# Attention steps ahead of whole convolutions, copies in smaller groups, and an earlier direct product

### What does this kernel compute?

```python
# layer 0, then layer 1; x is (16, 256, 64, 64)
x = x + L0(_gn(x), ...)
x = x + L1(_gn(x), ...)

def _L1_conv_ref(x, w_qkv, w_dw, w_pw, w_proj, ...):
    qkv = _conv1x1(x, w_qkv)                                  # 256 -> 768 channels
    dw = conv_general_dilated(qkv, w_dw, padding=2, ...)      # 5x5, one filter per channel
    dwg = dw.reshape(B, G, 768 // G, H, W)
    agg = jnp.einsum('goi,bgihw->bgohw', w_pw, dwg).reshape(B, 768, H, W)
    ms = jnp.concatenate([qkv, agg], axis=1)
    t = ms.reshape(B, HEADS_EFF, 3 * DIM, hw).transpose(0, 1, 3, 2)
    q = jax.nn.relu(t[..., :DIM])
    k = jax.nn.relu(t[..., DIM:2 * DIM])
    v = jnp.pad(t[..., 2 * DIM:], ..., constant_values=1.0)   # a column of ones
    kv = jnp.einsum('bhnd,bhne->bhde', k, v)
    out = jnp.einsum('bhnd,bhde->bhne', q, kv)
    out = out[..., :-1] / (out[..., -1:] + ATT_EPS)
    proj = _conv1x1(out, w_proj)                              # 512 -> 256 channels
    return proj * inv[None, :, None, None] + (bn_beta - bn_mean * inv)[None, :, None, None]
```

### What was edited?

Attention steps of the first three quads move to even slots, which are ahead of a whole convolution, and some of them to later ones. A convolution is now split 10 and 5 terms, so that the first part reads the high half of `CT` only; it signals the end of each part, and the load of each half waits for its own. There are four loads of half the size per convolution. The four copies are split around the eviction of the values, and those of the first two convolutions are spread over the direct units. In `finish` the direct product of chunk 2 stands ahead of the loop, and denominators and direct products follow the output product of a chunk instead of leading it. `project_first` starts on the high halves. On GpSimd the zeroing of `QKV`'s edges stands behind the normalisation of layer 1 instead of ahead of it. A gather of quads 0 and 1 moves one convolution later in the DMA queue. The diff leaves out declarations, the moved block where it is deleted, and waits that follow it.

```diff
--- before.py
+++ after.py
@@ -63,7 +64,7 @@
 STEPS = PAIRS * CONVS // 2
 RING = 4
 CWR = 4
-FIRST = 8
+FIRST = 2 * TAPS
 QR4 = 4
 LATE = {TY * j: NC // 2 + j for j in range(NC // 2)}
 WS = 1024.0
...
@@ -377,16 +380,21 @@
         def slot_steps(s):
 
             steps = []
-            for q in range(QUADS):
-                steps += {5: [("trans", q, 0)], 6: [("trans", q, 1), ("kv", q, 0)], 7: [("kv", q, 1)], 8: [("sel", q, 0)],
-                          9: [("den", q, 0), ("p", q, 0)], 10: [("den", q, 1)]}.get(s - 2 * TY * q, [])
+            late = {0: (12, 10, 14), 1: (12, 10, 14), 2: (10, 9, 11)}
+            for q in range(QUADS - 1):
+                den0, sel, den1 = late[q]
+                steps += {5: [("trans", q, 0)], 6: [("trans", q, 1)], 8: [("kv", q, 0), ("kv", q, 1)], sel: [("sel", q, 0)],
+                          den0: [("den", q, 0), ("p", q, 0)], den1: [("den", q, 1)]}.get(s - 2 * TY * q, [])
+            q = QUADS - 1
+            steps += {5: [("trans", q, 0)], 6: [("trans", q, 1), ("kv", q, 0)], 7: [("kv", q, 1)], 8: [("sel", q, 0)],
+                      9: [("den", q, 0), ("p", q, 0)], 10: [("den", q, 1)]}.get(s - 2 * TY * q, [])
             steps += {2: [("dkv", 0, DU - 2), ("dturn", 0, 0)], 3: [("dkv", 0, DU - 1)], 4: [("turn", 0, 0)],
                       5: [("weights", 0, 0)]}.get(s, [])
             last = QUADS - 1
             steps += {0: [("q", 0, 0)],
                       1: [("fd", 0, 0), ("q", 0, 1)],
                       2: [("fd", 0, 1), ("q", 0, 2), ("norm", 0, 0)],
-                      3: [("norm", 0, 1), ("high", 0, 0), ("scale", last, 0)],
+                      3: [("norm", 0, 1), ("high", 0, 0), ("scale", last, 0), ("keep", last, 0)],
                       4: [("high", 0, 1), ("fd", 0, 2), ("rest", 0, 0)],
                       5: [("scale", last, 1), ("rest", 0, 1), ("q", 0, 3)]}.get(s - 2 * CONVS, [])
             return steps
...
                         q, ty = n // TY, n % TY
 
-                        sp.wait_ge(s_conv, pp * CONVS + n + 1)
-                        if q == 0:
-                            sp.wait_ge(s_plo, pp * TY * NC + units_of(ty))
-                        for g in range(2):
-                            sp.dma_start(CT[32:96, n % 2, g, :, :].rearrange("p h x -> p (h x)"),
-                                         QKV[32 * q + g:32 * q + 32:2, ty, :, :, :, :].rearrange("c t h b w -> c (t h b w)")
-                                         ).then_inc(s_ct[n % 2], 16)
+                        for h in range(2):
+                            if h == 0:
+                                sp.wait_ge(s_convh, pp * CONVS + n + 1)
+                                if q == 0:
+                                    sp.wait_ge(s_plo, pp * TY * NC + units_of(ty))
+                            else:
+                                sp.wait_ge(s_conv, pp * CONVS + n + 1)
+                            for g in range(2):
+                                sp.dma_start(CT[32:96, n % 2, g, h, :],
+                                             QKV[32 * q + g:32 * q + 32:2, ty, :, h, :, :].rearrange("c t b w -> c t (b w)")
+                                             ).then_inc((s_ct, s_cl)[h][n % 2], 16)
                         if n + 1 < CONVS:
                             conv_weights(pp, pair, n + 1)
                         if ty == 0 and q >= 1:
                             output_weights(pp, pair, q - 1)
-                        if ty == 1 and q >= 2:
+                        if ty == 2 and q >= 2:
                             gather(pp, q - 2)
...
@@ -643,6 +656,15 @@
                         pool.tensor_tensor(xs, HB[:, d % NH, 0, :], xs, ALU.add).then_inc(s_x1, 1)
 
 
+                gate(pool, s_gn, img * 2 + 2)
+                for c in range(NC):
+                    if c in BY_DVE:
+                        continue
+                    if c >= NH:
+                        gate(pool, s_lo1, img * NC + c + 1 - NH)
+                    affine(HB, c, c % NH, s_h1, lambda k, c: X[:, k, c * C:(c + 1) * C])
+
+
                 gate(pool, s_y, (img + 1) * NC)
                 for ty in range(TY):
...
@@ -673,9 +685,10 @@
                             if what == "q":
                                 take_q(pp, h)
 
+                    take_q(pp, 4)
                     for c in range(4, NC + 4):
-                        if c < NC:
-                            take_q(pp, c)
+                        if c + 1 < NC:
+                            take_q(pp, c + 1)
                         d = c - 4
                         if d == 0:
                             continue
...
@@ -885,6 +897,10 @@
                             act.activation((OK[:, :] if ty == 0 else OQ[:, q % 2, :]).rearrange("p (a b) -> p a b", a=2),
                                            PS[:, 2 * (n % 2):2 * (n % 2) + 2, :], ACT.Relu, scale=SCA[:, 0:1]).then_inc(s_ev[ty], 1)
 
+                    normal_high(pp, 2)
+                    invert(pp, 3)
...
@@ -893,12 +909,10 @@
                         if d >= 2:
                             act.wait_ge(s_fo, pp * NC + d - 1)
                         act.activation(QAS[:, 0, d % 2, :], attended(d), ACT.Copy).then_inc(s_fah, 1)
-                        if 2 <= d + 1 < NC:
-                            normal_high(pp, d + 1)
                         if 3 <= d + 2 < NC:
-                            invert(pp, d + 2)
-                        if d == 1 and last_pair(img, pair):
-                            rstd(img * 2 + 3)
+                            normal_high(pp, d + 2)
+                        if 4 <= d + 3 < NC:
...
@@ -1070,14 +1085,13 @@
 
                 return bc(PS[:, bank, 0:32].rearrange("p (o m) -> p o m", o=1), [P, 4, 32])
 
-            def lower_rows(pp, n):
+            def shifted_rows(pp, n, h, low):
 
                 m = n % 2
-                dve.wait_ge(s_ct[m], (pp * (CONVS // 2) + n // 2 + 1) * 32)
-                for h in range(2):
-                    for to, low in ((0, 32), (96, 64)):
-                        V.tensor_copy(CT[to:to + 32, m, :, h, 0:NB * WP],
-                                      CT[low:low + 32, m, :, h, WP:(NB + 1) * WP]).then_inc(s_cth, 1)
+                to = {32: 0, 64: 96}[low]
+                dve.wait_ge((s_ct, s_cl)[h][m], (pp * (CONVS // 2) + n // 2 + 1) * 32)
+                V.tensor_copy(CT[to:to + 32, m, :, h, 0:NB * WP],
+                              CT[low:low + 32, m, :, h, WP:(NB + 1) * WP]).then_inc(s_cth, 1)
 
             def attend1(img, pair):
 
@@ -1092,16 +1106,16 @@
                                            op1=ALU.subtract).then_inc(s_plo, 1)
                     if pair == 0 and n in LATE:
                         low1(img, LATE[n])
-                lower_rows(pp, 0)
                 for u in range(DU):
-                    if u == DU - 1:
-                        lower_rows(pp, 1)
                     dve.wait_ge(s_dt, pp * DU + u + 1)
                     if u >= 2:
                         dve.wait_ge(s_dkv, pp * DU + u - 1)
                     V.tensor_scalar(VTb[0:TP, u % 2, :, :, 0:32],
                                     PS[0:TP, DBANK[u % 2] + 1, :].rearrange("p (j g m) -> p j g m", j=4, g=4),
                                     MX[0:TP, 1, 1:2], None, ALU.mult).then_inc(s_dv, 1)
+                    if u in DIRECT_COPIES:
+                        n, j = DIRECT_COPIES[u]
+                        shifted_rows(pp, n, j // 2, (32, 64)[j % 2])
 
                 dve.wait_ge(s_dkv, pp * DU + DU)
                 V.tensor_tensor(KVM[:, :].rearrange("p (g m) -> p g m", g=4), blocks(7), m8.rearrange("p (g m) -> p g m", g=4),
...
@@ -1170,6 +1185,9 @@
                             dve.wait_ge(s_at, pp * 2 * QUADS + 2 * q)
                         V.tensor_scalar(OV[:, :].rearrange("p (a b) -> p a b", a=2), PS[:, 2 * (n % 2):2 * (n % 2) + 2, :],
                                         SCA[:, 0:1], None, ALU.mult).then_inc(s_ev[1], 1)
+                    if s % 2 == 1 and 2 <= n + 1 < CONVS:
+                        for low in (32, 64):
+                            shifted_rows(pp, n + 1, 1, low)
                     if last_pair(img, pair) and s % 2 == 1:
                         e = n - STAT_SLOT
                         if 0 <= e < NC:
@@ -1182,19 +1200,16 @@
 
             def finish(img, pp, last):
 
+                if last:
+                    variance(img * 2 + 3)
                 normal(pp, 2)
+                normal_low(pp, 2)
+                relu_q(pp, 4)
                 dve.wait_ge(s_fah, pp * NC + 1)
                 V.tensor_tensor(QAS[:, 1, 0, :], attended(0), QAS[:, 0, 0, :].bitcast(F32), ALU.subtract).then_inc(s_fal0, 1)
-                if last:
-                    variance(img * 2 + 3)
-                for c in range(1, NC + 3):
-                    d = c - 1
-                    if 4 <= c + 2 < NC:
-                        relu_q(pp, c + 2)
-                    if 2 <= d < NC:
-                        normal_low(pp, d)
```

(103 more changed lines are left out.)

2 lines of the change are left out of this document (1 added, 1 removed).

### Where does the old version spend its time?

One profiled execution on the slowest core, in us unless ns is written; L12 is line 12 of the kernel. 1 busy time (PEld: TensorE's weight loads), 2 busy tenths in 40 slices (PEclk: granted clock), 3 DMA queues, 4 the chain that ended last, 5 costly groups with the idle time before them and its releaser, 6 DMA issues.

```text
span 967.5 us, 27077 instructions; the slowest of 8 cores (953.7 to 967.5 us)
## 1 busy us (share of the span) xinstructions
PE 775.7 (80%) x11810; PEld 451.9 (47%) x11810; DVE 693.6 (72%) x1076; ACT 454.7 (47%) x702; POOL 309.1 (32%) x331
## 2 busy tenths in 40 slices
PE   0688775988787998878798988498878799887877
PEld 0366333464344646434455743246434464634445
DVE  5899487658668755788887848765766875567676
ACT  0786574534336442222677748353533644322263
POOL 0769687001114200111487508800111420001142
PEclk9999796989999999999998979699999999999999
DMA  8032510216541022875156000021554102146506
GB/s 267 20 122 69 138 69 0 63 35 139 123 107 46 1 63 57 206 195 120 23 160 212 3 1 1 0 52 41 132 135 108 45 1 56 42 109 154 108 22 174
DMA packets 50469, 82.71 MB, mean 85 GB/s; under 512 B 5296, under 2 KB 33712, under 8 KB 49328
## 3 DMA queue, kind: packets, MB, share of 16 engines
q1 hardware_dynamic: 50352, 80.98, 33.4%
HBM read 31.06 MB, written 13.11 MB: 46 GB/s over the span
## 4 chain that ended last, share of the span: by engine, by line
PE 50%; DVE 19%; issue 10%; DMA 9%; SPq 6%; ACT 4%; POOL 3%; DVEq 0%; ACTq 0%; POOLq 0%
PE PS L1500 11%; PE PS L1582 9%; DMA CT<-QKV 6%; DVE CT L1079 5%; PE PS L1617 4%; PE PS L1684 3%; PE PS L1450 3%; PE PS L1434 3%; PE PS L1524 3%; SPq L498 3%; PE PS L1693 2%; PE PS L1421 2%; PE PS L1387 2%; SPq L526 2%; DMA QA<-OQ 2%
## 5 line engine op out<-in xcount | busy, mean ns | idle before, releaser
L1582 PE MATMUL PS<-CT,CW 64*32 64x512 f16 x5760 | 183.3, 386 | 23.9 <-DVE CT L1079 19.9
L1079 DVE COPY CT<-CT 32x2176 f16<-32x2176 f16 x192 | 160.0, 833 | 22.3 <-DMA CT<-QKV 17.0
L672 POOL TENSOR_TENSOR OQ<-OQ,DN 128x512 f32<-128x512 f32 x24 | 31.0, 1290 | 453.9 <-ACT DN L871 453.9
L1582 PEld LDWEIGHTS PS<-CT,CW 64*32 64x32 f16 x5760 | 80.2, 93 | 101.2 <-issue 50.8
L1500 PE MATMUL PS<-XN,W 128*128 128x512 f16 x528 | 115.3, 379 | 1.9 <-DVE QKV L1089 0.9
L1089 DVE SCALAR_TENSOR_TENSOR QKV<-PS,QKV 128x512 f16<-128x512 f32 x96 | 65.3, 690 | 49.1 <-ACT QKV L838 49.1
L838 ACT ACTIVATE QKV<-PS 128x512 f16<-128x512 f32 x96 | 56.9, 598 | 71.8 <-PE PS L1500 66.8
L1500 PEld LDWEIGHTS PS<-XN,W 128*128 128x128 f16 x528 | 51.2, 98 | 65.2 <-DVE QKV L1089 1.9
L1617 PE MATMUL PS<-QS_SPLIT,PA 128*128 128x512 f32 x192 | 52.0, 410 | 10.6 <-DVE QS_SPLIT L1187 10.6
L1434 PE MATMUL PS<-QS_SPLIT,PD 128*128 128x512 f32 x192 | 55.9, 427 | 4.3 <-DVE QS_SPLIT L1061 4.3
L564 POOL TENSOR_TENSOR CT<-QKV 128x512 f32<-128x512 f16 x32 | 38.7, 1225 | 54.0 <-DVE QS_SPLIT L1061 34.6
(11 more groups left out here) (175 smaller groups left out, 1523.2 us busy)
## 6 DMA issues: line engine op xcount, KB each, us to landing
CT<-QKV SPq DMA_DIRECT2D x96, 289.0 KB, 4.1
XN<-in_x SPq DMA_DIRECT2D x16, 512.0 KB, 6.3
X<-in_x SPq DMA_DIRECT2D x4, 2048.0 KB, 10.0
QA<-OQ SPq DMA_DIRECT2D x64, 128.0 KB, 4.2
out_y<-X SPq DMA_DIRECT2D x16, 512.0 KB, 4.0
CW<-wc_split SPq DMA_DIRECT2D x48, 160.0 KB, 4.1
WPA<-in_wpa SPq DMA_DIRECT2D x16, 128.0 KB, 4.3
wc_split<-CW SPq DMA_DIRECT2D x24, 80.0 KB, 1.8
```

Source lines behind the costliest of these rows:

```text
L1079: V.tensor_copy(CT[to:to + 32, m, :, h, 0:NB * WP], CT[low:low + 32, m, :, h, WP:(NB + 1) * WP]).then_inc(s_cth, 1)
L1582: last = MM_(PS[32 * g:32 * g + 32, 2 * m + R, :].rearrange("p (b w) -> p b w", w=W), CW[64 * R:64 * R + 64, n % CWR, g % 2, a, dx, :], mv ...
```

### What were the times without the change?

| | |
|---|---|
| median of 3 runs | 969.22 us (968.63 to 974.6) |
| profiled execution | 969.36 us |
| span of its slowest core | 967.5 us (cores 953.7 to 967.5) |
| TensorE matmul busy | 775.7 us (80%) |
| VectorE busy | 693.6 us (72%) |
| ScalarE, GpSimd busy | 454.7 us (47%), 309.1 us (32%) |
| granted TensorE clock, cores | 0.943 to 0.956 |
| convolutions of the first pair, 208 to 289 us | TensorE busy 67.31 of 81 us, VectorE 56.18 |
| its finish, 289 to 327 us | TensorE busy 32.93 of 38 us |
| its direct turns, 191 to 208 us | TensorE busy 13.74 of 17 us, granted clock 0.80 |

### Did it help?

New time over old: 0.9506, so faster.

The changed kernel takes 920.74 us (median of 4 runs) against 970.48 us for the kernel before on the same chip. The medians differ by 49.7 us. The ratio of the mean times is 0.9506, with a 95% interval of 0.9425 to 0.9587, which is 48 us of 970. The forecast was 935 us, in a range of 914 to 957.

What follows compares the result with a forecast made beforehand. TensorE was taken to set the pace, busy for 67.31 of 81 us of a pair's convolutions, idling on late VectorE work. Gains of 42 us, less 8 us, took 969 to 935 us, range 914 to 957.

Steps and rivals of the forecast that it cites:

- Step 1: Convolutions: two copies ahead of the values' eviction and two behind remove most of TensorE's 21.7 us wait to turn keys and values; 16 us.
- Step 2: Convolutions' 19.9 us wait for copies: earlier release of the high halves starts copies sooner; 6 us.
- Step 3: Direct units' 11.0 us wait behind the first copies: spread copies fit between evictions, and the 0.80 clock recovers a little; 10 us.
- Step 4: Finish: the direct product of chunk 2 fits in TensorE's 10.6 us wait for the first attended chunk; 6 us.
- Step 5: Start: moving GpSimd's zeroing off a tiny VectorE copy, and starting the projection earlier, gives 2 us per image; 4 us.
- 8 us taken off: Deduction from the summed gains for waits on the four smaller loads and the later gathers; 8 us.
- The rival: DMA queue: a gather awaiting a later denominator delays loads, doubled loads cost issue time; 978 us; slower by over 1%: 0.04.

### Why was the prediction right as a whole, and where its steps were wrong?

**Outcome.** The forecast was 935 us with a range of 914 to 957; the kernel took 920.74 us, and its ratio to the kernel before is 0.9506, some 48 us. By stages the convolutions gave 39.1 us and the direct units 15.9, the start and the middle layer 0 gave 6.0, the projections took back 2.9 and the finish 8.9. The time lies in the range, but partly by luck, as errors of both signs met. The convolutions and the direct units gave 55.0 us, where the forecast had 32 and took 8 off. The finish lost 8.9 us, where it was to gain 6. With the finish alone put back to its old order the kernel took 911.2 us (973.63 for the kernel before on that chip), which lies below the range.

**The main cause.** The copies on VectorE that prepare the next convolution were late, and TensorE's waits, also those ahead of other steps, came from that. In the convolutions its matmuls were busy for 267.3 of 322.1 us before and for 262.2 of 283.0 after, so most of the gain was idle time. Three parts of the change bear on it, each shown by a run. With the changed kernel's four loads of a half put back to two, the convolutions became 23.5 us longer. With its attention steps (and the gathers of two quads) put back between the parts of a convolution, they became 16.9 longer. The spreading of the direct units' copies, put alone into the kernel before, shortens those units from 63.6 to 47.8 us, which is the whole of that stage's gain. The first two numbers were each taken with the rest of the change in place, and need not add up to the 39.1 us; the new split of a convolution into 10 and 5 terms was not run alone.

**Step 1, the eviction between the copies (forecast 16 us): the right cause in the wrong kernel.** The forecast put TensorE's 21.7 us ahead of the turn of keys and values down to an eviction that stood behind four copies. In the kernel before that is so: the reordering alone removed the wait (1.2 us left) and gave 11 us, or 14.0 of the convolutions' time. In the changed kernel it is worth next to nothing: with all four copies ahead of the eviction again, the convolutions took 285.2 us instead of 283.0. The copies end there at about the time when the convolution ends, since their loads come sooner, and a first part of ten terms (2.4 us, before it had eight and took 1.9) covers the eviction. The forecast took the copies that stood just ahead of the eviction for the cause, and did not ask why they ran so late. At the place that it read, VectorE had first stood idle for 1.63 us until TensorE had done a step between the two parts of the convolution; the four copies stood behind it, and took 5.13 us, where four took 2.96 us at 229.30, while GpSimd multiplied beside them twice (start us, us):

```profile
235.59 1.27 POOL L672 TENSOR_TENSOR OQ<-OQ,DN 128x512 f32<-128x512 f32 x1 [68.47 <-ACT DN L871]
...
238.85 1.30 POOL L672 TENSOR_TENSOR OQ<-OQ,DN 128x512 f32<-128x512 f32 x1 [1.99 <-ACT DN L871]
```

**Step 2, the earlier loads (forecast 6 us): the sum's most undersized term, and for the wrong reason.** It was taken from the wait for copies, 19.9 us, on account of the earlier release. Four loads against two were worth 23.5 us, and the early release only 3.1 of them: with four loads that all wait for the convolution's end, the stage took 286.1 us. What is left is that a load of 144.5 KB lands in 2.7 to 2.9 us and one of 289 KB in 4.1, and that the copies of one half need only that half; the two were not parted. With two loads some 8 of the 23.5 us were matmuls that ran longer (busy for 270.1 us against 262.2), on core 0 at a granted clock of 0.96 to 0.98 and not 1.00. The place of the attention steps, worth 16.9 us, had no term of its own. The forecast gave the convolutions 22 us in all; they gave 39.1. The 8 us taken off for more loads and later gathers did not show in them.

**Step 3, the direct units (forecast 10 us): right, and undersized.** They gave 15.9 us. The wait of 11.0 us went as forecast. The clock did more than was allowed for: TensorE's matmuls were busy for 50.5 us of the stage before and for 45.2 after (medians of the cores), which is 5.3 of the 15.9. In the first pair of one core the clock was granted at 0.80 before and at 1.00 after. Before, TensorE stalled for 2.75 us there, and from 196 to 202 us, within and behind the stall, it was granted 0.50, the lower level of 1.2 GHz; the two turns in that time took 1.96 and 1.97 us, where later ones took 1.12. The Trainium skill, on its page "TensorE: Matmul & The Clock Gate", in the section on what is actually happening, says that the throttled state is the default and that activity releases it; the trace agrees, as the slow turns stand right behind the stall.

**Step 4, the finish (forecast a gain of 6 us): wrong in sign.** It lost 8.9 us. The forecast saw TensorE idle for 10.6 us ahead of the first output product and took it that the direct product of chunk 2 would fit in the gap. TensorE works in order, so a product placed ahead must be ready, and it was not: in the first pair it ran from 288.13 to 289.77 us, when the output product's own input was nearly there, and in the second it waited 1.82 us for ScalarE. The output product behind it started 18.2 us after the last convolution instead of 17.0, and in the second pair 20.7 instead of 17.6. Then only a short denominator was left between output products 0 and 1, and the next direct product, which needs the PSUM bank of chunk 0, waited for its eviction: waits of this kind came to 8.2 us in 8 places, two in each pair, and were not there before. Most of the loss lies in the second pair of the first image, whose finish grew from 44.1 to 48.2 us up to its last output product; the other three grew by 0.7 to 0.8 us each. With the old order put back on all engines the finish took 171.6 us, 9.9 less, and the kernel 911.2 us, against 973.63 for the kernel before on that chip. That the order is the cause is shown; the share of each engine's reordering was not taken apart.

**Step 5, the start (forecast 4 us): 3.1 net.** The start and the middle layer 0 became 6.0 us shorter; the projections, which begin sooner but still wait for GpSimd's chunks, became 2.9 longer. The tiny copy of the statistics, which took 1.77 us beside GpSimd's zeroing, takes 0.17 us with the zeroing elsewhere. The Trainium skill's "GPSIMD Engine Reference", in the section Specifications, says that GpSimd's SBUF interfaces are shared with VectorE and that this contends with VectorE instructions in a two-port mode or with two SBUF inputs; the trace fits this as to the timing, as the long copy ended at 149.46 us and the zeroing at 149.43, but no row shows whether the copy ran in such a mode. This part was not run alone.

**The rival.** A gather in the in-order DMA queue that holds up later loads was to cost enough to end at 978 us. The gathers did stand ahead of loads: in the first pair one held the queue from 243.05 to 246.88 us, and the next loads went out at 246.93. But the queue waited for the inputs of gathers for 68.6 us in all, where it had waited 75.1 before, and the stage in which they stood was the one that gained most.

### What carries over to other kernels?

When an engine waits for an instruction that is itself late, follow it back through the releasing engine's list: the reordering next to the wait may be worth 14 us alone and 2 us once its input comes early. Two halves of a transfer with a semaphore each, so that the first half can be worked on while the second lands, were worth more here than an earlier release of the buffer. A gap ahead of a critical instruction of an in-order engine is only free for work whose inputs are ready when the gap opens, and whose removal from its old place does not take the time that an eviction needed.

### What did the runs show of the hardware?

Half the bytes did not halve a load: 289 KB landed in 4.1 us and 144.5 KB in 2.7 to 2.9 us, at twice the number of loads, with the queues' share of busy time nearly as before (33.4% and 34.5%). The same copy of 32 by 2176 half-precision elements on VectorE took 714 ns at best and 833 ns in the mean before, 752 ns after. It was stretched beside a multiply on GpSimd. Before, over all cores, the 1265 copies with GpSimd idle beside them took 0.72 us in the mean and none over 0.73; the 173 with its multiply of `OQ` beside them for at least half of their length took 1.63, up to 1.85. The copies of over 0.9 us cost 20.1 us of VectorE's time per core before and 9.6 after, counted above 0.72 us each (medians). No run took this apart, and it does not set the time by itself: with two loads per convolution it was 6.9 us, in a kernel slower than the changed one. And a single stall of 2.75 us on TensorE cost more than itself: the granted clock fell to 0.50 in it, and each of the two turns behind it took some 0.85 us more than the later ones.
